# State space: from one pass over all chunks per state to one pass over all states per chunk, with the scan's factor in PSUM

## The chip, the cores and the metric

The kernel runs on one core of a Trainium2 chip. It is one program in which five engines work side by side, each through its own list of instructions in order, and wait for one another through semaphores: TensorE (PE, matrix products into PSUM), VectorE (DVE), ScalarE (ACT), GpSimd (POOL) and SyncE (SP, transfers). The metric is the device time of one execution in microseconds; less is better.

## What is computed

A stack of seven residual blocks over x of 8 sequences by 256 steps by 128 channels, each behind a layer norm. The change touches the sixth of them, a selective state space. Every other block stays.

```
def _L1_attn_b_ref(u, A_log, W_xdt, b_xdt, W_dt, b_dt, W_B, b_B, W_C, b_C, D):
    A = -jnp.exp(A_log)                                             # 128 channels x 16 states
    x_dt = jnp.einsum('btd,rd->btr', u, W_xdt) + b_xdt
    dt = jax.nn.softplus(jnp.einsum('btr,dr->btd', x_dt, W_dt) + b_dt)
    Bt = jnp.einsum('btd,nd->btn', u, W_B) + b_B
    Ct = jnp.einsum('btd,nd->btn', u, W_C) + b_C
    def step(h, inputs):
        u_t, dt_t, B_t, C_t = inputs
        A_bar = jnp.exp(dt_t[:, :, None] * A[None, :, :])
        B_bar = dt_t[:, :, None] * B_t[:, None, :]
        h = A_bar * h + B_bar * u_t[:, :, None]
        y_t = jnp.sum(h * C_t[:, None, :], axis=-1) + D * u_t
        return (h, y_t)
...
x = x + _L1_ffn_ref(_layernorm(x, axis=-1), ...)                    # product keys
x = x + _L1_attn_b_ref(_layernorm(x, axis=-1), ...)                 # state space
x = x + _L1_ffn_ref(_layernorm(x, axis=-1), ...)                    # product keys
```

## The kernel before, in words

Activations lie with the 128 channels on the partitions and all 2048 positions along the row (`k.xT`, and `k.zT` after the norm). They are worked in four chunks (NC) of 512 positions (CW), two sequences each. One chunk of one of the 16 states (NS) is called a unit here; there are 64.

The function `state_space` has three parts. First the norm (`ln`), the same helper as in every stage. Then a part that forms, for all four chunks, what the recurrence needs: two projections on PE (`project`, L1445 to the 64 rows `xdt`, L1446 to the 32 rows of B and C), a third from `xdt` to the step sizes (L1455), ACT's copies out of PSUM (`rows_in`), three bf16 slices of the B and C rows in `parts` (L1512 on ACT, L1572 on DVE, L1425 on POOL, with the remainder `bc_rest` from L1561 on DVE), and the softplus (`v` and `neg` on DVE, two functions on ACT, then `dt` and `dtu` on DVE). Its chunks overlap, but the loop starts only when all four are done.

Then the loop over units, states outside and chunks inside, as a hardware loop with its first two and last two states written out. A unit passes through all engines: PE spreads its row of B and its row of C over the partitions (L1470, L1476, products with a 0/1 matrix `pick`, into two banks each); ACT copies B to SBUF as `Bs` (L1542) and forms the scan's factor exp(dt A) as `Ab` in SBUF (L1544); POOL forms `Bu` = `Bs` times `dtu` (L1433); DVE runs the recurrence as one scan over 512 positions from `Ab` and `Bu` (L1598, to `h`) and multiplies it by C, which it reads from PSUM (L1602, to `hc`); PE adds `hc` into the chunk's accumulator by a product with the identity (L1486, fp32, two passes). The four accumulators take four banks. `a_now` (L1588, DVE) picks the state's column of A for ACT. Behind the loop DVE adds D times u and the accumulator to x (L1608, L1613).

The order on each engine is the order of the code. Every list is worked strictly in order: an instruction that waits holds up all that stands behind it on its engine.

Of the kernel before, what the change touches and what calls it, by code (L numbers as in the profile page):

```python
# [23 lines left out]
NS, DTR = 16, 64  # L24
PH, NK = 8, 32
# [1341 lines left out]
def state_space(nc, k):  # L1367
# [3 lines left out]
    with ctx:  # L1371
        ln = Norm(k, sem, "ss")
        one = sb("one", [128, 1])
        xdt = sb("xdt", [DTR, 2, CW])
        v, neg = sb("v", [128, 2, CW]), sb("neg", [128, 2, CW])
        dt, dtu = sb("dt", [128, N]), sb("dtu", [128, N])
        bc, bc_rest, bc_mid = sb("bc", [2 * NS, 2, CW]), sb("bc_rest", [2 * NS, 2, CW]), sb("bc_mid", [2 * NS, 2, CW], BF16)
        parts = sb("parts", [6 * NS, N], BF16)
# [3 lines left out]
        h, hc, a_now = sb("h", [128, NC, CW]), sb("hc", [128, NC, CW]), sb("a_now", [128, 2])  # L1382
        set_up, picked, A_step = sem("set_up"), sem("picked"), sem("A_step")
        xdt_mm, xdt_ready, dt_mm, bc_mm, v_ready, neg_ready = sem("xdt_mm"), sem("xdt_ready"), sem("dt_mm"), sem("bc_mm"), sem("v_ready"), sem("neg_ready")
        ex_ready, log_ready, dt_ready, dtu_ready = sem("ex_ready"), sem("log_ready"), sem("dt_ready"), sem("dtu_ready")
        bc_ready, hi_ready, rest_ready, mid_ready, parts_ready = sem("bc_ready"), sem("hi_ready"), sem("rest_ready"), sem("mid_ready"), sem("parts_ready")
        b_mm, c_mm, bs_ready, ab_ready, bu_ready = sem("b_mm"), sem("c_mm"), sem("bs_ready"), sem("ab_ready"), sem("bu_ready")
        h_ready, hc_ready, y_mm, zd_ready, x_done, a_now_ready = sem("h_ready"), sem("hc_ready"), sem("y_mm"), sem("zd_ready"), sem("x_done"), sem("a_now_ready")
        pick_ready, mid_moved, restart = sem("pick_ready"), sem("mid_moved"), sem("restart")

        def wait(e, s, v):
            if not (isinstance(v, int) and v <= 0):
                e.wait_ge(s, v)
# [5 lines left out]
        def every_state(e, step):  # L1399

            step(0, 0)
            step(1, 1)
            with e.Fori(1, NS // 2 - 1) as i:
                step(2 * i, 0)
                step(2 * i + 1, 1)
            step(NS - 2, 0)
            step(NS - 1, 1)

        with nc.Block() as block:
            @block.gpsimd  # L1410
            def _(e):
                e.memset(one[:, :], 1.0).then_inc(set_up, 1)
                e.wait_ge(set_up, 1)
                e.memset(Ab[:, :, :].rearrange("p c (b t) -> p (c b) t", t=T)[:, :, 0:1], 0.0).then_inc(restart, 1)
# [6 lines left out]

                for c in range(NC):
                    u = c % 2
                    e.wait_ge(mid_ready, c + 1)
                    e.tensor_tensor(parts[4 * NS:6 * NS, chunk(c)], bc_rest[:, u, :], bc_mid[:, u, :], ALU.subtract).then_inc(parts_ready, 1)  # L1425
                e.wait_ge(dtu_ready, NC)

                def state(n, s):
                    for c in range(NC):
                        g = n * NC + c  # L1430
                        e.wait_ge(bs_ready, g + 1)
                        wait(e, h_ready, g - NC + 1)
                        e.tensor_tensor(Bu[:, c, :], Bs[:, c, :], dtu[:, chunk(c)], ALU.mult).then_inc(bu_ready, 1)  # L1433
                every_state(e, state)

            @block.tensor
            def _(e):
                ln.pe(e)

                def project(c):  # L1440
                    e.wait_ge(ln.z_ready, NC if c == 0 else c + 1)
                    if c >= 2:
                        e.wait_ge(xdt_ready, c - 1)
                        e.wait_ge(bc_ready, c - 1)
                    e.matmul(k.bank[c % 2][0:DTR, :], k.w_xdtT, k.zT[:, chunk(c)], start=True, stop=True).then_inc(xdt_mm, 1)  # L1445
                    e.matmul(k.bank[4 + c % 2][0:2 * NS, :], k.w_bcT, k.zT[:, chunk(c)], start=True, stop=True).then_inc(bc_mm, 1)  # L1446

                project(0)
                for c in range(NC):
                    if c + 1 < NC:  # L1450
                        project(c + 1)
                    e.wait_ge(xdt_ready, c + 1)
                    if c >= 2:
                        e.wait_ge(v_ready, c - 1)
                    e.matmul(k.bank[2 + c % 2][:, :], k.w_dtT, xdt[:, c % 2, :], start=True, stop=True).then_inc(dt_mm, 1)  # L1455
                e.wait_ge(parts_ready, NC)
                e.wait_ge(mid_moved, NC)
                e.wait_ge(v_ready, NC)
                e.wait_ge(pick_ready, 1)

                def row_of(n):

                    return pick[:, bass.ds(n, 1), :].rearrange("p a m -> p (a m)")


                def spread_b(n, c):

                    wait(e, bs_ready, n * NC + c - 1)
                    n, c = n + c // NC, c % NC
                    e.matmul(k.bank[c % 2][:, :], row_of(n), parts[:, chunk(c)], start=True, stop=True).then_inc(b_mm, 1)  # L1470

                def spread_c(n, c):

                    wait(e, hc_ready, n * NC + c - 1)
                    n, c = n + c // NC, c % NC
                    e.matmul(k.bank[2 + c % 2][:, :], row_of(n + NS), parts[:, chunk(c)], start=True, stop=True).then_inc(c_mm, 1)  # L1476
# [19 lines left out]
            def _(e):  # L1496
# [4 lines left out]
                def rows_in(c):  # L1501
                    u = c % 2
                    e.wait_ge(xdt_mm, c + 1)
                    if c >= 2:
                        e.wait_ge(dt_mm, c - 1)
# [670 lines left out]
```

## Time and profile before

| | |
|---|---|
| time, median of 3 runs | 1392.2 us (1390.47 to 1394.51) |
| the profiled execution: its own time / its span in the trace | 1394.6 us / 1392.5 us |
| state space in the trace, from its first norm product to its last addition | 902.7 to 1083.3 us |
| its first scan, and the end of its last product by C | 939.9 us, 1078.3 us |
| busy over the whole span: PE, DVE, ACT, POOL | 79%, 77%, 45%, 38% |
| granted TensorE clock, mean over the span | 0.803 |

The span goes from the first to the last instruction; the time of the execution has 2.1 us more around it. The granted clock is 1 at TensorE's full 2.4 GHz and 0.5 at 1.2 GHz; a value between is a mixture of the two over a stretch. In the rows further down, times are microseconds from the start of the span; a duration reported for an instruction includes its end, which the next one on the same engine can overlap by about 0.09 us.

### The profile page before, as it was taken

Reading aid. Unit: us, or ns where it says so; the run is one execution under the profiler, and the core shown is the slowest. Engines: PE = TensorE matmul, PEld = TensorE weight load, DVE = VectorE, ACT = ScalarE, POOL = GpSimd, SP = SyncE. Lnnn points to the kernel's source line nnn. Section 1 sums busy time; section 2 is a strip of 40 time slices with the busy share of each in tenths; the row PEclk is TensorE's granted clock in tenths of the full one; section 3 lists DMA queues with packets and bytes.
Section 4 is the critical chain, followed back from the end, with each engine's and each line's share of the span. In section 5 each row is a group of like instructions: output and inputs, shape, how many; then the busy total and the mean of one; then the engine's idle time right before and its main releaser. Section 6 shows DMA issues by size and latency. Waiting matters only on the chain. (4 is left out here: it accounts for less than half of the span.)

```text
span 1392.5 us, 25937 instructions
## 1 busy us (share of the span) xinstructions
PE 1098.5 (79%) x8921; PEld 740.7 (53%) x8921; DVE 1075.0 (77%) x3603; ACT 632.6 (45%) x1048; POOL 531.2 (38%) x459
## 2 busy tenths in 40 slices
PE   6579985788887997454999998866666459998897
PEld 2337762233335773113888888812222148887897
DVE  4649986767528995959989997269999598999981
ACT  4357764144565775343333333165554433333330
POOL 2238984000024993312222222129998122222211
PEclk9789995599998998766677667678999756667777
DMA  7000006222000000000000000000000000000001
GB/s 192 1 0 1 0 1 145 39 47 43 8 0 1 1 0 0 0 0 1 2 2 3 2 2 2 1 0 1 0 0 0 1 1 2 2 2 2 2 2 31
DMA packets 29362, 18.89 MB, mean 14 GB/s; under 512 B 2859, under 2 KB 28220, under 8 KB 29244
## 3 DMA queue, kind: packets, MB, share of 16 engines
q1 hardware_dynamic: 26072, 14.74, 5.2%
q10 hardware_dynamic: 3172, 2.62, 0.6%
q8 instruction: 68, 1.11, 0.3%
q14 instruction: 50, 0.41, 0.1%
HBM read 12.96 MB, written 4.19 MB: 12 GB/s over the span
## 5 line engine op out<-in xcount | busy, mean ns | idle before, releaser
L1739 PE MATMUL psum<-rows,onehot 64*64 64x32 f16 x4096 | 261.5, 296 | 4.8 <-DVE onehot L2053 4.8
L1739 PEld LDWEIGHTS psum<-rows,onehot 64*64 64x64 f16 x4096 | 259.6, 219 | 6.9 <-DVE onehot L2053 5.3
L1927 POOL TENSOR_TENSOR WG<-WG,G 128x1024 f32<-128x1024 f32 x32 | 75.5, 2360 | 361.8 <-DVE share L2033 274.5
L600 POOL TENSOR_TENSOR hl<-h,hcut 128x512 fp32r<-128x512 f32 x128 | 183.6, 1469 | 46.8 <-DVE hcut L130 46.8
L1433 POOL TENSOR_TENSOR Bu<-Bs,dtu 128x512 f32<-128x512 f32 x64 | 133.5, 2113 | 6.9 <-ACT Bs L1542 5.8
L1845 ACT ACTIVATE high_part_of<-psum 128x512 f32<-128x512 f32 x64 | 38.3, 599 | 178.7 <-PE psum L1739 178.7
L1712 PE MATMUL psum<-zT,key_inT 128*64 128x128 f32 x1024 | 79.5, 322 | 42.0 <-ACT sims L1802 25.7
L992 ACT ACTIVATE P<-psum 128x1024 f32<-128x1024 f32 x64 | 65.6, 1024 | 100.7 <-PE psum L1039 100.7
L130 DVE TENSOR_SCALAR hcut<-h 128x512 uint32<-128x512 uint32 x128 | 110.0, 900 | 0.0
L1712 PEld LDWEIGHTS psum<-zT,key_inT 128*64 128x64 f32 x1024 | 71.3, 166 | 61.4 <-ACT sims L1802 39.8
L680 ACT ACTIVATE h<-psum,smallT 128x512 f32<-128x512 f32 x128 | 85.2, 688 | 38.6 <-PE psum L138 38.6
L1144 DVE TENSOR_REDUCE m<-psum 128x2 f32<-128x512 f32 x128 | 81.2, 684 | 24.2 <-PE psum L1018 21.9
L1598 DVE TENSOR_TENSOR_SCAN h<-Ab,Bu 128x512 f32<-128x512 f32 x64 | 95.2, 1488 | 2.8 <-POOL Bu L1433 2.2
L2067 DVE TENSOR_TENSOR WG<-psum,high_part_of 128x512 f32<-128x512 f32 x64 | 42.9, 686 | 62.5 <-ACT high_part_of L1845 62.0
L778 DVE TENSOR_TENSOR h<-psum,h 128x512 f32<-128x512 f32 x128 | 81.9, 680 | 1.4 <-PE psum L628 1.4
L1979 DVE FIND_INDEX8 topi<-tops,sims 128x8 uint32<-128x32 f32 x512 | 83.0, 185 | 0.0
L688 ACT ACTIVATE hh<-hcut 128x512 fp32r<-128x512 f32 x128 | 73.8, 623 | 14.7 <-DVE hcut L130 14.7
L1703 PE MATMUL psum<-M,xn 128*128 128x512 f32 x64 | 55.9, 1025 | 28.8 <-ACT xn L1788 26.2
L1018 PE MATMUL psum<-slots 48*128 48x256 bf16 x256 | 53.4, 323 | 27.6 <-DVE m L1144 18.9
L1054 PE MATMUL psum<-P,Vh 128*32 128x256 f32 x512 | 71.6, 402 | 3.9 <-ACT P L992 2.9
L2053 DVE TENSOR_TENSOR onehot<-low_no,lowT 128x4096 f16<-128x4096 f16 x32 | 71.8, 2284 | 0.0
L1754 PE MATMUL psum<-WG,key_out 64*128 64x128 f32 x1024 | 66.7, 290 | 5.4 <-POOL WG L1927 5.4
(295 smaller groups left out, 2291.7 us busy)
## 6 DMA issues: line engine op xcount, KB each, us to landing
slots<-attention_parts SPq DMA_DIRECT2D x32, 96.0 KB
attention_parts<-parts ACTq DMA_DIRECT2D x18, 128.0 KB, 4.1
slots<-attention_parts SPq DMA_DIRECT2D x32, 64.0 KB
xin<-in_L_attn_a_x_dram SPq DMA_DIRECT2D x4, 256.0 KB, 4.3
w<-in_L_ffn_w_dram SPq DMA_DIRECT2D x1, 1024.0 KB, 5.7
key_out<-in_L_ffn_key_out_dram SPq DMA_DIRECT2D x2, 512.0 KB
slots<-attention_parts SPq DMA_DIRECT2D x32, 32.0 KB
out_dram<-xout SPq DMA_DIRECT2D x4, 256.0 KB, 2.9
```

The costliest lines, as they stand in the source:

```text
L130: return e.tensor_scalar(dst.bitcast(U32), src.bitcast(U32), CUT, CUT, ALU.logical_shift_right, ALU.logical_shift_left)
L600: e.tensor_tensor(hl[:, x % 4, s, :], h[:, x % 4, s, :], hcut[:, x % 4, s, :], ALU.subtract).then_inc(low_ready, 1)
L680: e.activation(h[:, x % 4, s, :], k.bank[j % 4][:, :], ACT.Relu, bias=k.b1[:, j:j + 1]).then_inc(h_ready, 1)
L688: e.activation(hh[:, x % 4, s, :], hcut[:, x % 4, s, :], ACT.Copy).then_inc(hh_ready, 1)
L778: e.tensor_tensor(h[:, x % 4, s, :], k.bank[W0 + x % 2][:, :], h[:, x % 4, s, :], ALU.mult).then_inc(hw_ready, 1)
L1144: e.tensor_reduce(m[:, g // 8, h:h + 2], k.bank[g % 2].rearrange("p (a t) -> p a t", a=2), AX.X, ALU.max)\
L1433: e.tensor_tensor(Bu[:, c, :], Bs[:, c, :], dtu[:, chunk(c)], ALU.mult).then_inc(bu_ready, 1)
L1598: e.tensor_tensor_scan(h[:, c, :], Ab[:, c, :], Bu[:, c, :], 0.0, ALU.mult, ALU.add).then_inc(h_ready, 1)
L1712: mm = e.matmul(k.bank[A0 + t % 2][r * LOW:(r + 1) * LOW, j * 128:(j + 1) * 128], k.key_inT[:, (4 * t + j) * LOW:(4 * t + j + 1) * LOW], k ...
L1739: mm = e.matmul(k.psum[half, O0 + n // 16, (n % 16) * 2 * HI:(n % 16 + 1) * 2 * HI], onehot[half, a, :, n], rows[half, :, :, a * OW + n], ...
L1927: e.tensor_tensor(WG[:, :, half], WG[:, :, half], G[:, :, half], ALU.mult).then_inc(wg_ready, 1)
L1979: i = e.max_index(topi[:, w, t * PH + h, :], tops[:, w, t * PH + h, :], sims[:, t, g:g + NK])
```

## The change

The loop is turned round: chunks outside, 16 states inside, all 64 units written out, with no hardware loop. Only chunk 0's rows and steps are formed ahead of it. Those of chunk c+1 are formed inside chunk c, at fixed states n: PE's three projections behind states 5, 6 and 8, ACT's parts of it ahead of 6, 7, 9 and 11, DVE's ahead of 8, 10 and 13, POOL's ahead of 10. The addition of D times u (`skip`) stands ahead of state 14, the addition of a chunk's accumulator (`add`) ahead of state 2 of the next chunk, the last one behind the loop.

ACT writes the factor into two PSUM banks in place of four SBUF buffers, so it may be two units ahead of the scan, not four; DVE's scan reads it from there. The two banks come from the accumulators: two at a time are needed now. `Bs`, `Bu` and `hc` stay four deep (RING). ACT takes the column of A straight from `k.A`, so `a_now` goes. ACT copies B of unit g+1 before it forms the factor of unit g.

```diff
-        Bs, Ab, Bu = sb("Bs", [128, NC, CW]), sb("Ab", [128, NC, CW]), sb("Bu", [128, NC, CW])
+        Bs, Bu = sb("Bs", [128, RING, CW]), sb("Bu", [128, RING, CW])
+        B_BANK, C_BANK, A_BANK, Y_BANK = 0, 2, 4, 6
...
             @block.tensor
-                project(0)
-                for c in range(NC):
+                def rows_x(c):
+                    if c >= 2:
+                        e.wait_ge(x_done, c - 1)
+                    if c == 1:
+                        e.wait_ge(bc_ready, 1)
+                    e.matmul(rows_bank(c)[0:DTR, :], k.w_xdtT, k.zT[:, chunk(c)], start=True, stop=True).then_inc(xdt_mm, 1)
+                def rows_bc(c):
+                    if c:
+                        e.wait_ge(xdt_ready, c + 1)
+                    e.matmul(rows_bank(c, 1)[0:2 * NS, :], k.w_bcT, k.zT[:, chunk(c)], start=True, stop=True).then_inc(bc_mm, 1)
+                def steps(c):
+                    e.wait_ge(xdt_ready, c + 1)
...
+                e.wait_ge(ln.z_ready, 1)
+                rows_x(0)
+                rows_bc(0)
+                steps(0)
...
+                for g in range(UNITS):
+                    c, n = g // NS, g % NS
+                    if g + 3 < UNITS:
+                        spread_b(g + 3)
+                    if g + 2 < UNITS:
+                        spread_c(g + 2)
+                    e.wait_ge(hc_ready, g + 1)
+                    e.matmul(k.bank[Y_BANK + c % 2][:, :], k.ident[:, :], hc[:, g % RING, :], start=(n == 0),
+                             stop=(n == NS - 1)).then_inc(y_mm, 1)
                     if c + 1 < NC:
+                        if n == 5:
+                            rows_x(c + 1)
+                        if n == 6:
+                            rows_bc(c + 1)
+                        if n == 8:
+                            steps(c + 1)
...
             @block.scalar
+                def x_in(c):
+                    e.wait_ge(xdt_mm, c + 1)
+                    wait(e, dt_mm, c)
+                    e.activation(xdt[:, :], rows_bank(c)[0:DTR, :], ACT.Identity, bias=k.vec(V_BXDT)[0:DTR, :]).then_inc(xdt_ready, 1)
...
+                def factor(g):
+                    c, n = g // NS, g % NS
+                    e.wait_ge(dt_ready, c + 1)
+                    wait(e, h_ready, g - 1)
+                    e.activation(after_first(k.bank[A_BANK + g % 2][:, :]), after_first(dt[:, c % 2, :]), ACT.Exp,
+                                 scale=k.A[:, n:n + 1]).then_inc(ab_ready, 1)
...
+                for g in range(UNITS):
+                    c, n = g // NS, g % NS
                     if c + 1 < NC:
-                        rows_in(c + 1)
-                    softplus(c)
...
-                        e.activation(after_first(Ab[:, c, :]), after_first(dt[:, chunk(c)]), ACT.Exp,
-                                     scale=a_now[:, s:s + 1]).then_inc(ab_ready, 1)
-                every_state(e, state)
+                        if n == 6:
+                            x_in(c + 1)
+                        if n == 7:
+                            bc_in(c + 1)
+                        if n == 9:
+                            mid_in(c + 1)
+                        if n == 11:
+                            softplus(c + 1)
+                    if g + 1 < UNITS:
+                        b_in(g + 1)
+                    factor(g)
...
             @block.vector
+                for g in range(UNITS):
+                    c, n = g // NS, g % NS
+                    if c and n == 2:
+                        add(c - 1)
                     if c + 1 < NC:
...
+                        if n == 8:
+                            rest(c + 1)
+                        if n == 10:
+                            steps_in(c + 1)
+                            middle(c + 1)
+                        if n == 13:
+                            steps_out(c + 1)
+                    if n == 14:
+                        skip(c)
+                    e.wait_ge(ab_ready, g + 1)
+                    e.wait_ge(bu_ready, g + 1)
+                    wait(e, hc_ready, g - 1)
+                    e.tensor_tensor_scan(h[:, g % 2, :], k.bank[A_BANK + g % 2][:, :], Bu[:, g % RING, :], 0.0,
+                                         ALU.mult, ALU.add).then_inc(h_ready, 1)
+                    e.wait_ge(h_ready, g + 1)
+                    e.wait_ge(c_mm, g + 1)
+                    wait(e, y_mm, g - RING + 1)
+                    e.tensor_tensor(hc[:, g % RING, :], k.bank[C_BANK + g % 2][:, :], h[:, g % 2, :], ALU.mult).then_inc(hc_ready, 1)
+                add(NC - 1)
```

The order on ACT before, from the last chunk's part of the rows to the first units of the loop:

```order
L1522 ACTIVATE bc_mid<-bc_rest 32x512
L1524 ACTIVATE neg<-neg 128x512
L1526 ACTIVATE neg<-neg,one 128x512
L1542 ACTIVATE Bs<-psum 128x512
L1544 ACTIVATE Ab<-dt,a_now 128x2x255
L1542 ACTIVATE Bs<-psum 128x512
L1544 ACTIVATE Ab<-dt,a_now 128x2x255
```

The order on ACT now, inside chunk 0, from the factor of state 5 to that of state 7 (`psum<-dt,A` is the factor; the copy of B ahead of each factor belongs to the unit after it):

```order
L1543 ACTIVATE psum<-dt,A 128x2x255
L1511 ACTIVATE xdt<-psum,smallT 64x512
L1537 ACTIVATE Bs<-psum 128x512
L1543 ACTIVATE psum<-dt,A 128x2x255
L1516 ACTIVATE bc<-psum,smallT 32x512
L1519 ACTIVATE parts<-bc 32x512
L1537 ACTIVATE Bs<-psum 128x512
L1543 ACTIVATE psum<-dt,A 128x2x255
```

The next chunk's copies out of PSUM, which stood ahead of the whole loop, now stand between the factors of states 5 and 6 and between those of 6 and 7.

The order on PE before, where the rows of the last chunk end and the loop begins:

```order
L1445 MATMUL psum<-zT,smallT 64x512
L1446 MATMUL psum<-zT,smallT 32x512
L1455 MATMUL psum<-xdt,smallT 128x512 x2
L1470 MATMUL psum<-parts,pick 128x512
L1476 MATMUL psum<-parts,pick 128x512
```

The order on PE now, inside chunk 0, around states 5 and 6 (L1471 spreads B, L1477 spreads C, L1492 adds `hc` to the accumulator; L1444 and L1449 are `rows_x` and `rows_bc` of chunk 1):

```order
L1471 MATMUL psum<-parts,pick 128x512
L1477 MATMUL psum<-parts,pick 128x512
L1492 MATMUL psum<-hc,ident 128x512
L1444 MATMUL psum<-zT,smallT 64x512
L1471 MATMUL psum<-parts,pick 128x512
L1477 MATMUL psum<-parts,pick 128x512
L1492 MATMUL psum<-hc,ident 128x512
L1449 MATMUL psum<-zT,smallT 32x512
```

Each of the next chunk's two projections now stands behind an accumulation of `hc`, that of state 5 and that of state 6.

## Rows read from the trace of the kernel before

**Rows 1.** Windows: length, busy us (x instructions) of PE, PEld, DVE, ACT, POOL, clock.

```profile
560.00:598.00 38.00, 15.01 (x20) 5.33 (x20) 34.95 (x34) 9.85 (x12) 12.05 (x10) 0.67 0.00 0
940.00:950.00 10.00, 7.25 (x15) 2.90 (x15) 9.86 (x10) 4.99 (x10) 7.69 (x5) 0.58 0.00 0
1000.00:1040.00 40.00, 27.24 (x75) 8.99 (x73) 39.12 (x44) 22.24 (x38) 39.98 (x19) 1.00 0.00 0
```

**Rows 2.** Tiles Bu and h: duration ns min/median/max, first and last start us.

```profile
L1433 POOL TENSOR_TENSOR Bu<-Bs,dtu x64: 1270/2182/2192, 938.5 to 1072.4; 128x512 f32<-128x512 f32 x64
...
L1598 DVE TENSOR_TENSOR_SCAN h<-Ab,Bu x64: 1214/1501/2206, 939.9 to 1076.3; 128x512 f32<-128x512 f32 x64
L1602 DVE TENSOR_TENSOR hc<-psum,h x64: 691/691/693, 942.2 to 1077.6; 128x512 f32<-128x512 f32 x64
```

**Rows 3.** Timeline, one unit late in the loop: start us, duration us, engine, line.

```profile
1069.30 0.69 DVE L1602 TENSOR_TENSOR hc<-psum,h 128x512 f32<-128x512 f32 x1
...
1070.04 0.39 PE L1476 MATMUL psum<-parts,pick 96*128 96x512 bf16 x1 [0.68 <-DVE hc L1602]
...
1070.27 1.02 PE L1486 MATMUL psum<-hc,ident 128*128 128x512 f32 x2
...
1071.13 0.38 PE L1470 MATMUL psum<-parts,pick 96*128 96x512 bf16 x1
...
1071.55 0.60 ACT L1542 ACTIVATE Bs<-psum 128x512 f32<-128x512 f32 x1 [0.94 <-PE psum L1470]
1072.04 0.71 ACT L1544 ACTIVATE Ab<-dt,a_now 128x510 f32<-128x510 f32 x1
```

**Rows 4.** Timeline, the loop's last unit, the stage's end, the next stage's start.

```profile
1076.33 1.21 DVE L1598 TENSOR_TENSOR_SCAN h<-Ab,Bu 128x512 f32<-128x512 f32 x1
...
1077.58 0.69 DVE L1602 TENSOR_TENSOR hc<-psum,h 128x512 f32<-128x512 f32 x1
1078.18 2.73 DVE L1608 SCALAR_TENSOR_TENSOR zT<-zT,smallT,xT 128x512 f32<-128x512 f32 x4
...
1080.83 2.48 DVE L1613 TENSOR_TENSOR xT<-psum,zT 128x512 f32<-128x512 f32 x4
...
1084.64 3.75 PE L70 MATMUL psum<-xT,centre 128*128 128x512 f32 x4 [5.19 <-PEq L154]
```

**Rows 5.** Timeline, norm's end to the first scan: the rows and steps formed ahead.

```profile
910.63 0.67 ACT L102 ACTIVATE logv<-psum,eps_ln 128x512 f32<-128x512 f32 x1
...
915.31 0.68 ACT L1510 ACTIVATE bc<-psum,smallT 32x512 f32<-32x512 f32 x1 [0.66 <-PE psum L1446]
916.02 0.63 ACT L1512 ACTIVATE parts<-bc 32x512 bf16<-32x512 f32 x1
916.68 0.68 DVE L1561 TENSOR_TENSOR bc_rest<-bc,parts 32x512 f32<-32x512 f32 x1 [3.92 <-ACT parts L1512]
...
919.41 1.07 PE L1445 MATMUL psum<-zT,smallT 128*64 128x512 f32 x2
919.52 0.75 DVE L1563 TENSOR_SCALAR v<-psum,smallT 128x512 f32<-128x512 f32 x1 [2.16 <-PE psum L1455]
...
920.30 0.69 DVE L1565 SCALAR_TENSOR_TENSOR neg<-v 128x512 f32<-128x512 f32 x1
...
921.39 1.12 PE L1455 MATMUL psum<-xdt,smallT 64*128 64x512 f32 x2
921.69 0.72 ACT L1526 ACTIVATE neg<-neg,one 128x512 f32<-128x512 f32 x1
922.32 0.67 ACT L1506 ACTIVATE xdt<-psum,smallT 64x512 f32<-64x512 f32 x1
...
924.06 0.28 DVE L1572 COPY parts<-bc_mid 32x512 bf16<-32x512 bf16 x1
...
925.10 1.52 DVE L1577 TENSOR_TENSOR dtu<-dt,zT 128x512 f32<-128x512 f32 x1
...
939.91 2.21 DVE L1598 TENSOR_TENSOR_SCAN h<-Ab,Bu 128x512 f32<-128x512 f32 x1 [2.23 <-POOL Bu L1433]
```

More of the change, by code:

```diff
@@ L1373, in state_space @@
         one = sb("one", [128, 1])
[L1374 to L1378, printed above, removed]
+        xdt = sb("xdt", [DTR, CW])
+        v, neg = sb("v", [128, CW]), sb("neg", [128, CW])
+        dt, dtu = sb("dt", [128, 2, CW]), sb("dtu", [128, 2, CW])
@@ L1391, in wait @@
+        B_BANK, C_BANK, A_BANK, Y_BANK = 0, 2, 4, 6
+        UNITS = NC * NS
         def wait(e, s, v):
-            if not (isinstance(v, int) and v <= 0):
+            if v > 0:
                 e.wait_ge(s, v)
@@ L1459, in _ @@
[L1459 to L1476, printed above, removed]
@@ L1478, in state @@
-                def state(n, s):
-                    end = isinstance(n, int) and n == NS - 1
-                    for c in range(NC):
-                        if not (end and c + 3 >= NC):
-                            spread_b(n, c + 3)
-                        if not (end and c + 2 >= NC):
-                            spread_c(n, c + 2)
-                        e.wait_ge(hc_ready, n * NC + c + 1)
-                        e.matmul(k.bank[4 + c][:, :], k.ident[:, :], hc[:, c, :], start=isinstance(n, int) and n == 0,
-                                 stop=end).then_inc(y_mm, 1)
@@ L1546, in _, with b_in @@
-                every_state(e, state)
+                    e.activation(neg[:, :], neg[:, :], ACT.Ln, bias=one[:, 0:1]).then_inc(log_ready, 1)
+                def b_in(g):
+                    e.wait_ge(b_mm, g + 1)
+                    wait(e, bu_ready, g - RING + 1)
+                    e.activation(Bs[:, g % RING, :], k.bank[B_BANK + g % 2][:, :], ACT.Copy).then_inc(bs_ready, 1)
+                def factor(g):
[4 more added lines that the diff above has]
+                                 scale=k.A[:, n:n + 1]).then_inc(ab_ready, 1)
@@ L1603, in _ @@
-                column(0, 0)
-                e.wait_ge(restart, 1)
-                every_state(e, state)
-                for c in range(NC):
-                    e.scalar_tensor_tensor(out=k.zT[:, chunk(c)], in0=k.zT[:, chunk(c)], scalar=k.vec(V_D),
-                                           in1=k.xT[:, chunk(c)], op0=ALU.mult, op1=ALU.add).then_inc(zd_ready, 1)
-                for c in range(NC):
-                    e.wait_ge(zd_ready, c + 1)
-                    e.wait_ge(y_mm, (NS - 1) * NC + c + 1)
-                    e.tensor_tensor(k.xT[:, chunk(c)], k.bank[4 + c][:, :], k.zT[:, chunk(c)], ALU.add).then_inc(x_done, 1)
+                e.wait_ge(ln.z_ready, NC)
```

212 lines of the change are left out of this document (100 added, 112 removed).

## Prediction, before the changed kernel was run

> **What bounds the kernel now.** I read the page first: over the whole span no engine is the bound, PE and DVE are both busy for three quarters of it. So the stage that changes has to be read by itself. The windows put a number on its steady part: of 40 us in the loop DVE is busy 39.1 and POOL 40.0, PE 27.2, ACT 22.2, at full clock [rows 1]. DVE and POOL are the pair that sets the loop's pace, so I went to their tiles. `Bu` on POOL takes 2.18 us as a rule but 1.27 at its shortest; the scan takes 1.50 as a rule and 1.21 at its shortest; `hc` takes 0.69 every one of 64 times [rows 2]. The loop's last unit shows which of these belongs to the work: POOL has nothing left to do there, and scan and `hc` need 1078.18 - 1076.33 = 1.85 us [rows 4]. Over the loop a unit takes (1078.18 - 939.91) / 64 = 2.16 us [rows 4, 5]. So 0.31 us of each unit, the scan's extra 0.29 above all, is DVE and POOL shutting each other out. The scan reads two operands from SBUF. `hc` reads one from PSUM and one from SBUF, and never stretches although POOL is always busy: the second SBUF operand is what collides.
>
> Ahead of the loop stand 28.6 us between the norm's last logarithm (ends 911.30) and the first scan (939.91) [rows 5]; behind it 5.1 us of additions, 1078.18 to 1083.31 [rows 4].
>
> **The change, part by part.** The sum is made on the profiled execution (1394.6 us); the median of the runs is 2.4 us lower, and I put the difference on the median.
>
> *The start, -18.6 us.* PE may project chunk 0 as soon as the norm's logarithms are done, and goes on to the steps at once. From 911.35: `rows_x` 1.07, hand-over 0.1, `xdt` 0.67; `rows_bc` is done meanwhile, so `bc` starts about 913.5, its bf16 copy 0.71 later and takes 0.63 (914.85), the remainder 0.68 (915.55), `v` 0.78 to the start of `neg`, `neg` 0.69 (917.0), exponential and logarithm 1.42 (end of `neg` 920.99 to 922.41), `dt` like `neg` 0.69, `dtu` 0.72, `Bu` 1.27 [rows 2, 5]: first scan at about 921.3 in place of 939.9. If PE is at half clock there, 1 to 1.5 us less is gained.
>
> *The factor in PSUM, -19.9 us.* The scan now has the operands of `hc`, one from PSUM and one from SBUF. If it behaves as `hc` does, a unit takes the last unit's 1.85: 64 x 1.85 = 118.4 instead of 138.3. No row shows a scan out of PSUM. Bounds: nothing gained (it still collides), and 0.06 more each (`v`, from PSUM, takes 0.75 against 0.69 of `neg`, from SBUF [rows 5]), which is 3.8 us off the gain. I take the whole gain, since `hc` is the nearest row. POOL's 1.27 and ACT's 0.49 + 0.71 fit into 1.85. No row shows ACT writing PSUM; from `Bs` to `Ab` its 512 columns cost 0.60 to 0.71, and either is hidden in steady state: with two banks the factor follows the scan two units back, and by the hand-overs of [rows 3] (after `hc` 1.14 to the spread of B, 1.56 to `Bs`, 2.05 to the factor, 2.76 to its end) it is 0.8 us early for a scan 3.6 us after that `hc`.
> The Trainium skill (SBUF — State Buffer, "Who interferes with whom") says that DVE instructions with two SBUF inputs shut out GpSimd ones that read SBUF, and those with one don't. By that the term is the 19.9 taken; were the scan an exception it would be 0. The constant 691 ns of `hc` agrees for one form; no row here shows it for the scan.
>
> *Work put into the loop, +10.8 us.* For each of three chunks DVE does remainder 0.59, `v` 0.78, `neg` 0.60, copy 0.31, `dt` 0.72, `dtu` 0.60 (durations of [rows 5] less the 0.09 that the next one overlaps) = 3.6 us. Before, ACT and DVE did this side by side ahead of the loop; now DVE, the busiest engine, pays all of it.
>
> *The end, +1.4 us.* 5.13 go. In the loop four `skip` at 0.68 and three `add` at 0.62 come, and behind it the last accumulation and addition, 0.09 + 0.05 + 1.02 + 0.1 + 0.62 [rows 3, 4]: 6.5 in all.
>
> *New waits, +30.3 us.* This is the term that decides. The list of ACT puts the copy `xdt` of the next chunk between the factors of states 5 and 6; the list of PE puts `rows_x` behind the accumulation of state 5, which waits for `hc` of state 5. So DVE, having finished `hc` of state 5, can't scan state 6 before its factor, which stands behind a copy, which waits for a product that waits for that `hc`. In steps from the end of `hc`: spread of C and accumulation 1.14 (1069.99 to 1071.13), `rows_x` 1.07, hand-over 0.1, `xdt` 0.58, `Bs` 0.49, factor 0.71, hand-over 0.03 = 4.1 [rows 3, 5], where the scan would have started 0.09 before that end: 4.2 us with DVE idle. State 7 has the same ring through `rows_bc`: 1.14 + 1.07 + 0.1 + 0.71 + 0.54 + 0.49 + 0.71 + 0.03 = 4.8, so 4.9 lost. Two smaller ones: `v` ahead of state 10 waits for `steps` behind the accumulation of state 8: 1.14 + 1.12 + 0.05 = 2.3 after that `hc` against 1.76 of DVE's own work, 0.55; and ACT's softplus ahead of factor 11 needs 1.42 + 0.40 + 0.71 + 0.03 = 2.56 from the end of `neg`, against 0.22 + 1.85 on DVE, 0.5. Together 10.1 per chunk, three times. POOL's piece at state 10 has what it needs by then, and waits for nothing that DVE waits for.
>
> *The port again, +2.9 us.* `dtu` takes 1.52 when POOL holds it up [rows 5], 0.83 over 0.69. `dtu` (3) and `skip` (4) read two SBUF operands while POOL is at work two thirds of the time; I take half the cases: 7 x 0.83 / 2, between 0 and 5.8.
>
> *The clock, +9.5 us.* After the wait on its start PE is at half clock, as before (0.58 over 940 to 950 [rows 1]); C, accumulation and B take 1.35 of a unit at full clock [rows 3], so 2.7 at half, more than 1.85: two units, +1.5 (0 to 3). And the new waits leave PE idle: from the end of `rows_x` to the second small wait I count three spreads of B, two of C with accumulation and one projection, 4.1 us of work in 13. In 560 to 598 PE was busy 15.0 of 38 us, 39%, and the granted clock was 0.67: two thirds of the time at the lower level [rows 1]. The second ring and the wait for `steps` have about 2.0 us of PE work on the path each, which doubles there: 2 x 2.0 x 2/3 x 3 chunks = 8 (0 to 12).
> [...]
>
> *The next stage, -1.5 us.* PE idled 5.2 us at the seam and ran the first four centring passes in 3.75 us [rows 4]; two such passes of the accumulation take 1.02 [rows 3]. With about 2 us idle it should stay at full clock: 1.5, at most 1.8.
>
> Sum: -18.6 - 19.9 + 10.8 + 1.4 + 30.3 + 2.9 + 9.5 - 1.5 = +14.9, 1407 us.
>
> **The rivals.** *The clock holds.* PE never stands still for more than 2.3 us between two products in the waits, by my steps. Then the 9.5 fall away: +5.4, 1398. Against it speaks the 0.67 at a higher share.
> *The two rings do not bite (faster).* The place is ACT's wait for `rows_x` and `rows_bc`. If PE or ACT got round it, 27.3 us of waits and the 8 that hang on them go: -20.4, 1372. It decides from the point where the two cost less than 9.1 - 14.9 / 3 = 4.1 us a chunk. For it speaks that ACT has 1 us idle per unit [rows 3]; against it, that both lists are in order and every link has a row.
> *The scan still shuts POOL out.* Then 0.31 a unit stays: +19.9 less what POOL gets done in the waits, about 1426. Against it: `hc`.
>
> **How the numbers follow.** Forecast 0.53, the clock holds 0.25, the rings don't bite 0.13, the scan still collides 0.09. The forecast is the first: 1407; its own range by its bounds is 1400 to 1415. For 8 in 10 I leave out the faster rival and most of the last: 1393 to 1422. A measurement of this kernel can tell about 0.3%, 4.2 us. Slower: the forecast, the collision and most of the second, 0.75; within: the low end of the second, 0.12; faster: 0.13.
>
> **What the profile would show.** Right: the first scan near 921; scans of 1.21 throughout with `Bu` near 1.27; in three chunks DVE idle 4 to 7 us ahead of the scans of states 6 and 7, put down to the factor on ACT, and ACT waiting as long at `xdt` and `bc`; granted clock below 1 in these chunks and 1 in the last; the next stage's first centring under 2.5 us. Wrong: scans still at 1.50; no DVE gap at states 6 and 7; or a scan out of PSUM well over 1.3, which would add a cost per unit that I have set to nothing.

## The result, and the profile after

The changed kernel takes 1405.1 us in the median of 4 runs (1402.9 to 1407.7), the kernel before 1392.2 in 4 runs beside them: a ratio of 1.0093 with a 95% interval of 1.007 to 1.0116. It is slower by 0.9%, clear of the 0.3% that a measurement can tell. The profiled execution after took 1405.7 us, its span is 1403.9 us, 11.4 more than before; granted clock 0.79 over the span, before 0.80.

Where the 11.4 us are: the state-space stage runs from its first ScalarE instruction to the first centring product of the next stage. Before that was 902.69 to 1084.64 (its end in [rows 4]), after it is 900.28 to 1096.50: 181.95 against 196.22, so +14.3. The stages ahead of it, whose code is the same, ended 2.4 us earlier; over the profiles of this study, in all of which that code is the same, this start lies between 897 and 904. From the next stage to the end it is 307.9 before and 307.4 after. So the change is worth +14.3 in its own stage.

The stage's start and end, from the timeline of the changed kernel, in two pieces: the norm's last logarithm and the first scan, then the end of the loop.

```profile
908.22 0.67 ACT L103 ACTIVATE logv<-psum,eps_ln 128x512 f32<-128x512 f32 x1
...
918.91 1.23 DVE L1638 TENSOR_TENSOR_SCAN h<-psum,Bu 128x512 f32<-128x512 f32 x1 [1.57 <-POOL Bu L1433]
...
1092.70 2.02 PE L1492 MATMUL psum<-hc,ident 128*128 128x512 f32 x2 [0.73 <-DVE hc L1643]
1094.84 0.69 DVE L1609 TENSOR_TENSOR xT<-psum,zT 128x512 f32<-128x512 f32 x1 [2.19 <-PE psum L1492]
...
1096.50 3.50 PE L71 MATMUL psum<-xT,centre 128*128 128x512 f32 x4 [1.78 <-PEq L155]
```

From the end of that logarithm to the first scan there are now 10.0 us where there were 28.6 [rows 5]. At the end the last accumulation takes 2.02, twice the 1.02 of [rows 3], and the next stage's first centring passes take 3.50, hardly less than before [rows 4].

The tiles (duration ns min/median/max, first and last start):

```profile
L1433 POOL TENSOR_TENSOR Bu<-Bs,dtu x64: 1261/1268/1276, 917.5 to 1086.8; 128x512 f32<-128x512 f32 x64
L1638 DVE TENSOR_TENSOR_SCAN h<-psum,Bu x64: 1204/1212/1225, 918.9 to 1090.7; 128x512 f32<-128x512 f32 x64
L1643 DVE TENSOR_TENSOR hc<-psum,h x64: 691/692/693, 920.2 to 1092.0; 128x512 f32<-128x512 f32 x64
```

Against [rows 2] the scan has lost its 0.29 and `Bu` its 0.91, in all 64 units: with one operand in PSUM the scan and GpSimd no longer hold each other up. A unit in which nothing else happens takes 1.85 to 1.86 us from scan to scan; before it was 2.16 in the mean.

What was gained there is waited away elsewhere. VectorE's waits over the stage (us in total, times, longest):

```profile
DVE h L1638 <- ACT psum L1543: 33.7, 11, 6.7
...
DVE v L1581 <- PE psum L1455: 4.2, 3, 1.6
```

The scan waits 33.7 us for the factor that ScalarE writes to PSUM. Where, shows VectorE's timeline in chunk 0, from the scan of state 5 on:

```profile
929.06 1.21 DVE L1638 TENSOR_TENSOR_SCAN h<-psum,Bu 128x512 f32<-128x512 f32 x1
930.31 0.69 DVE L1643 TENSOR_TENSOR hc<-psum,h 128x512 f32<-128x512 f32 x1
935.12 1.22 DVE L1638 TENSOR_TENSOR_SCAN h<-psum,Bu 128x512 f32<-128x512 f32 x1 [4.12 <-ACT psum L1543]
936.37 0.69 DVE L1643 TENSOR_TENSOR hc<-psum,h 128x512 f32<-128x512 f32 x1
943.74 1.22 DVE L1638 TENSOR_TENSOR_SCAN h<-psum,Bu 128x512 f32<-128x512 f32 x1 [6.67 <-ACT psum L1543]
945.00 0.69 DVE L1643 TENSOR_TENSOR hc<-psum,h 128x512 f32<-128x512 f32 x1
945.61 0.67 DVE L1576 TENSOR_TENSOR bc_rest<-bc,parts 32x512 f32<-32x512 f32 x1
```

The wait named is for the factor, but ScalarE's rows at the same place show that the factor is not what is slow. ScalarE sits 4.89 and 6.24 us at the two copies of the next chunk's rows, with the factor behind them:

```profile
933.35 0.68 ACT L1511 ACTIVATE xdt<-psum,smallT 64x512 f32<-64x512 f32 x1 [4.89 <-PE psum L1444]
933.93 0.58 ACT L1537 ACTIVATE Bs<-psum 128x512 f32<-128x512 f32 x1
934.41 0.68 ACT L1543 ACTIVATE psum<-dt,A 128x510 f32<-128x510 f32 x1
941.32 0.68 ACT L1516 ACTIVATE bc<-psum,smallT 32x512 f32<-32x512 f32 x1 [6.24 <-PE psum L1449]
```

And TensorE's rows show what these two products wait for, and at what clock they run:

```profile
931.28 1.02 PE L1492 MATMUL psum<-hc,ident 128*128 128x512 f32 x2
932.24 1.07 PE L1444 MATMUL psum<-zT,smallT 128*64 128x512 f32 x2
934.56 0.39 PE L1471 MATMUL psum<-parts,pick 96*128 96x512 bf16 x1 [1.25 <-ACT Bs L1537]
937.12 0.61 PE L1477 MATMUL psum<-parts,pick 96*128 96x512 bf16 x1 [2.17 <-DVE hc L1643]
937.53 1.91 PE L1492 MATMUL psum<-hc,ident 128*128 128x512 f32 x2
939.37 1.91 PE L1449 MATMUL psum<-zT,smallT 128*32 128x512 f32 x2
```

Each projection (L1444, L1449) stands behind the accumulation of `hc` (L1492), and that behind VectorE's `hc` of 930.31 and 936.37. The ring is closed: VectorE waits for ScalarE, ScalarE for TensorE, TensorE for what VectorE finished last. In the second ring accumulation and projection take 1.91 each, the lower level (1.2 GHz), where those of the first took 1.02 and 1.07 at the upper one (2.4 GHz). From scan to scan the two rings take 6.06 and 8.62 us in chunk 0, 6.05 and 8.63 in chunk 1, 6.06 and 8.62 in chunk 2.

The windows (length, busy us and instructions of PE, PEld, DVE, ACT, POOL, clock) of the loop's start, the parts of the first three chunks with the waits, and the last chunk:

```profile
918.90:923.90 5.00, 2.98 (x6) 1.31 (x7) 4.88 (x6) 2.02 (x5) 3.55 (x3) 0.50 0.00 0
931.00:960.00 29.00, 18.81 (x35) 5.82 (x36) 16.43 (x20) 12.76 (x23) 11.16 (x9) 0.70 0.00 1
973.00:1003.00 30.00, 19.30 (x40) 5.75 (x39) 17.17 (x21) 11.96 (x21) 10.24 (x9) 0.77 0.00 1
1017.00:1046.00 29.00, 19.18 (x39) 5.46 (x37) 16.68 (x20) 11.57 (x20) 11.76 (x10) 0.76 0.00 1
1060.00:1092.70 32.70, 24.09 (x64) 7.92 (x64) 32.06 (x36) 17.90 (x31) 19.05 (x15) 1.00 0.00 1
```

In the chunks that prepare a next one VectorE is busy 16.4 to 17.2 of 29 to 30 us, in the last, which prepares none, 32.1 of 32.7 with the clock at 1.00. That is the fastest loop in either kernel; three chunks of four don't get it.

The operations that the change put between the units (mean ns behind the busy time):

```profile
L1603 DVE SCALAR_TENSOR_TENSOR zT<-zT,smallT,xT 128x512 f32<-128x512 f32 x4 | 3.0, 742 | 0.0
...
L1596 DVE SCALAR_TENSOR_TENSOR dt<-v,neg 128x512 f32<-128x512 f32 x4 | 2.7, 684 | 0.3 <-ACT neg L1532 0.3
...
L1576 DVE TENSOR_TENSOR bc_rest<-bc,parts 32x512 f32<-32x512 f32 x4 | 2.7, 672 | 2.0 <-ACT parts L1519 2.0
...
L1589 DVE COPY parts<-bc_mid 32x512 bf16<-32x512 bf16 x4 | 2.0, 494 | 0.1
```

None is stretched here but one copy, that of chunk 0 ahead of the loop (1.12; the three in the loop take 0.28). That will be different as soon as the waits are gone.

### The profile page after: what moved, and what is told of

It is laid out like the page before. It is cut to its first block and busy times, and to the rows that moved or that the text cites. A ratio compares the mean times of both kernels' runs of the same rounds, so it can differ in the third digit from the quotient of the medians.

```text
span 1403.9 us, 25649 instructions
## 1 busy us (share of the span) xinstructions
PE 1115.9 (79%) x8921; PEld 743.8 (53%) x8921; DVE 1054.7 (75%) x3588; ACT 629.5 (45%) x1048; POOL 477.4 (34%) x458
## 3 DMA queue, kind: packets, MB, share of 16 engines
q8 instruction: 69, 1.13, 0.3%
## 5 line engine op out<-in xcount | busy, mean ns | idle before, releaser
L1433 POOL TENSOR_TENSOR Bu<-Bs,dtu 128x512 f32<-128x512 f32 x64 | 80.6, 1268 | 84.4 <-ACT Bs L1537 82.0
L1638 DVE TENSOR_TENSOR_SCAN h<-psum,Bu 128x512 f32<-128x512 f32 x64 | 77.7, 1215 | 35.4 <-ACT psum L1543 33.7
L1492 PE MATMUL psum<-hc,ident 128*128 128x512 f32 x128 | 81.7, 725 | 2.0 <-DVE hc L1643 2.0
L779 DVE TENSOR_TENSOR h<-psum,h 128x512 f32<-128x512 f32 x128 | 81.9, 680 | 1.2 <-PE psum L629 1.2
```

What stands on the lines that cost most here:

```text
L779: e.tensor_tensor(h[:, x % 4, s, :], k.bank[W0 + x % 2][:, :], h[:, x % 4, s, :], ALU.mult).then_inc(hw_ready, 1)
L1433: e.tensor_tensor(Bu[:, g % RING, :], Bs[:, g % RING, :], dtu[:, c % 2, :], ALU.mult).then_inc(bu_ready, 1)
L1492: e.matmul(k.bank[Y_BANK + c % 2][:, :], k.ident[:, :], hc[:, g % RING, :], start=(n == 0), stop=(n == NS - 1)).then_inc(y_mm, 1)
L1638: e.tensor_tensor_scan(h[:, g % 2, :], k.bank[A_BANK + g % 2][:, :], Bu[:, g % RING, :], 0.0, ALU.mult, ALU.add).then_inc(h_ready, 1)
```

## The experiments

The theory: the loss is the two rings, that is the place of the next chunk's projections and of the copies that wait for them in two lists that are worked off in order; the PSUM factor is a gain that they hide. Its rivals: the loss is the VectorE work now inside the loop, or the lower clock. The first four runs shared a chip and the runs of the kernel before (1394.4 us in 13 runs), the last three another (1393.1 in 7). Ratios are to the kernel before; the changed kernel stands at 1.0093.

**Both rings opened.** TensorE gets the three projections earlier, ScalarE comes to its copies later, VectorE's and GpSimd's parts stay. So each copy finds its product done.

```diff
 (TensorE)
-                        if n == 5:
+                        if n == 2:
                             rows_x(c + 1)
-                        if n == 6:
+                        if n == 4:
                             rows_bc(c + 1)
-                        if n == 8:
+                        if n == 6:
                             steps(c + 1)
...
 (ScalarE: x_in stays at 6)
-                        if n == 7:
+                        if n == 8:
                             bc_in(c + 1)
-                        if n == 9:
+                        if n == 10:
                             mid_in(c + 1)
-                        if n == 11:
+                        if n == 13:
                             softplus(c + 1)
```

> The changed kernel (1405.1 us) with the next chunk's pieces formed at other states: on PE the projections behind states 2, 4 and 6 (not 5, 6 and 8), on ACT the copies ahead of states 6, 8, 10 and the softplus ahead of 13 (not 6, 7, 9, 11). Nothing is left out, no instruction is added. Theory of the rings (ACT's copies stand between a factor and the projection that waits for the scan before it): the waits of 4.21 and 6.77 us ahead of the scans of states 6 and 7, the 1.2 to 1.6 ahead of v and the 0.3 ahead of state 11 go, three times: 38 us less, 1367, with every scan 1.85 to 2.6 us behind the one before and PE at full clock from the fourth unit on. Rival, forming the rows inside the loop costs of itself (DVE's added work, PE's added products, the clock): the waits turn up at other states and the time stays above 1390.

Measured: 1379.2 us (1375.5 to 1382.1), ratio 0.9901 [0.9884, 0.9917]. The stage takes 169.2 us, 27.0 less than in the changed kernel, 12.8 less than before. The rings are the loss: without them the change is a gain of 1%. The lower clock is a part of their price and went with them: from the scan of state 4 to that of state 10 of chunk 0 the granted clock is 1.00 here (924.22 to 940.57), in the changed kernel 0.74 (927.20 to 953.01). The scan's waits for the factor fall from 33.7 us to 1.8, and those of `v`, 4.2 in the changed kernel, are gone from the list:

```profile
DVE h L1638 <- ACT psum L1543: 1.8, 6, 0.5
```

But it is 12 us short of what I expected, 11 of them in the stage. VectorE's groups in this run account for most of that:

```profile
L1576 DVE TENSOR_TENSOR bc_rest<-bc,parts 32x512 f32<-32x512 f32 x4 | 5.7, 1430 | 2.0 <-ACT parts L1519 2.0
L1589 DVE COPY parts<-bc_mid 32x512 bf16<-32x512 bf16 x4 | 4.8, 1209 | 0.1
L1596 DVE SCALAR_TENSOR_TENSOR dt<-v,neg 128x512 f32<-128x512 f32 x4 | 4.4, 1090 | 0.3 <-ACT neg L1532 0.3
L1603 DVE SCALAR_TENSOR_TENSOR zT<-zT,smallT,xT 128x512 f32<-128x512 f32 x4 | 4.3, 1071 | 0.0
```

These four, with `neg` (692 to 909) and `dtu` (692 to 928), take together 2.66 us more in the mean of a chunk than in the changed kernel, in all four 10.6 us. In the timeline the long ones start inside a `Bu` of GpSimd's, as the remainder here (932.19) beside the `Bu` of 932.05:

```profile
932.05 1.26 POOL L1433 TENSOR_TENSOR Bu<-Bs,dtu 128x512 f32<-128x512 f32 x1 [1.04 <-ACT Bs L1537]
...
932.19 1.67 DVE L1576 TENSOR_TENSOR bc_rest<-bc,parts 32x512 f32<-32x512 f32 x1
```

In the changed kernel the same remainder, at 945.61, took 0.67 with GpSimd's `Bu` over at 945.70, and `v`, `neg`, the copy and `dt` fell where GpSimd had nothing to do: behind the waits. Lying beside a `Bu` is not enough to be stretched: `v`, which reads PSUM, starts inside one in all three chunks with the rings open and takes its 0.74.

**Only the first ring opened.** Of that edit TensorE's first line alone: `rows_x` at state 2 in place of 5. The second ring stays, and nothing stands still ahead of it.

> The changed kernel with only the first projection moved, behind state 2 in place of 5; ACT's copy of it stays ahead of state 6, all else too. Theory (first ring 4.21 us; the second ring costs 4.9 by its steps and 1.9 more because PE has stood still in the first one and runs at half clock): the first wait goes, the second falls to about 4.9: 3 x (4.2 + 1.9) = 18 less, 1387. Rival, the 6.77 has another cause than the clock: only the first goes, 1392.5, and the wait ahead of state 7 stays at 6.7.

Measured: 1389.4 us (1387.7 to 1393.5), ratio 0.9968 [0.9957, 0.9979]. The first wait is gone; the second is 4.74 us in place of 6.67, in all three chunks:

```profile
935.34 1.22 DVE L1638 TENSOR_TENSOR_SCAN h<-psum,Bu 128x512 f32<-128x512 f32 x1 [4.74 <-ACT psum L1543]
```

TensorE's accumulation and projection ahead of that wait's end run at full clock now, and it is the next accumulation that has fallen to 1.91:

```profile
930.88 1.02 PE L1492 MATMUL psum<-hc,ident 128*128 128x512 f32 x2
931.84 1.05 PE L1449 MATMUL psum<-zT,smallT 128*32 128x512 f32 x2
...
937.75 1.91 PE L1492 MATMUL psum<-hc,ident 128*128 128x512 f32 x2
```

So the first wait's price is its own 4.2 and 1.9 more in the second ring, through the clock. Three times that is 18.4 (4.20 and 1.94 a chunk). The stage gets only 13.1 shorter (183.1 us): of the 18.4 the other intervals give back 6.2, and the end gains 0.9. The waits for `v`, now 5.7 us, are 1.5 of the 6.2. The rest is VectorE work that now meets a `Bu` (the intervals ahead of state 13 take 4.13 in two chunks in place of 3.18, one skip's takes 3.19 in place of 2.52), and units that wait for the factor behind the moved projection (2.11 to 2.40 in place of 1.86) or at the lower clock.

**The factor back in SBUF.** The changed kernel with two SBUF buffers for the factor in place of the two banks, as deep as those; order and waits as in the changed kernel.

```diff
+        Ab = sb("Ab", [128, 2, CW])
...
-                    e.activation(after_first(k.bank[A_BANK + g % 2][:, :]), after_first(dt[:, c % 2, :]), ACT.Exp,
+                    e.activation(after_first(Ab[:, g % 2, :]), after_first(dt[:, c % 2, :]), ACT.Exp,
...
-                    e.tensor_tensor_scan(h[:, g % 2, :], k.bank[A_BANK + g % 2][:, :], Bu[:, g % RING, :], 0.0,
+                    e.tensor_tensor_scan(h[:, g % 2, :], Ab[:, g % 2, :], Bu[:, g % RING, :], 0.0,
```

> The changed kernel with one thing undone: ACT writes the factor into two SBUF buffers, and the scan reads it from there. All orders, waits and depths stay. Theory (two SBUF operands of the scan shut out POOL and are shut out by it): Bu goes from 1.27 back to about 2.1 and the scan from 1.21 to 1.50 wherever units follow each other, some 50 to 60 units at 0.31: 15 to 19 us more, 1420 to 1424. Rival, the shorter unit comes from the order and the depth of the buffers, not from where the factor lies: 1405, scan and Bu as short as now.

Measured: 1433.6 us (1430.6 to 1438.1), ratio 1.0291 [1.0264, 1.0317]. The stage is 26.1 us longer than in the changed kernel. VectorE's scan in this run:

```profile
L1638 DVE TENSOR_TENSOR_SCAN h<-Ab,Bu 128x512 f32<-128x512 f32 x64 | 100.7, 1573 | 34.8 <-ACT Ab L1543 32.7 <-POOL Bu L1433 1.6
```

100.7 us in place of 77.7 is 23.0 of it; the skip connection, `dt` and the remainder, which now collide too (1123, 899 and 890 ns in place of 742, 684 and 672), are 3.3 more. The waits stay (32.7).

**The factor back in SBUF, the rings open.** The two edits together.

> The first experiment (rings open) with the factor in SBUF as in the second. With the waits gone POOL and DVE meet in nearly every unit: 0.31 x 64 = 20 us over the first experiment, 1387 if that comes to 1367. Rival, the two savings overlap (what the waits hide the port hides too): less than 10 us over the first experiment.

Measured: 1403.4 us (1401.3 to 1403.8), ratio 1.0063 [1.0046, 1.008], 24.2 above the run with the rings open; its stage is 22.0 longer. Its scans take 100.2 us in place of 77.7. By the stages the factor in PSUM is worth 26.1 us with the rings and 22.0 without them, more than the 19.9 that I gave it: the scan's mean with two SBUF operands is 1.57 us here, where it was 1.49 in the kernel before. Without the factor in PSUM, forming the rows inside the loop in this order does not pay even with the rings open.

**The skip connection off VectorE.** With the rings open VectorE is the bound, and its operations between the units are paid in full. Here GpSimd does the skip connection in two steps, ahead of its `Bu` of states 4 and 7: `scaled` multiplies zT by D, the new `skip` adds xT.

```diff
 (GpSimd)
+                        if n == 4:
+                            scaled(c)
+                        if n == 7:
+                            skip(c)
...
 (VectorE)
-                    if n == 14:
-                        skip(c)
```

> The kernel of the run with both rings opened (1379.2, at 0.9901 of before), with the skip connection taken from VectorE to GpSimd as two operations. Theory: in that kernel VectorE is busy 35.2 of 36 us in a chunk, so each operation put between its units is on the path at its own length; the skip there took 1.12 in three chunks, the VectorE work of 4 skips is about 4.2 with 0.1 of start each less overlap, so 1375 (0.987). Rival: GpSimd, with two more operations of 1 us or so a chunk, delays Bu or shuts VectorE out of the port, and nothing is gained: 1379.

Measured: 1374.6 us (1369.9 to 1376.0), ratio 0.9868 [0.9852, 0.9885]: as the theory had it. The interval that held the skip, 2.51 to 3.45 us with the rings open, is 1.85 or 1.86 in all four chunks, 4.0 us less in sum. (With the rings open the four skips took 1.12, 0.74, 1.68 and 0.74, not 1.12 in three chunks as the expectation has it; their sum is what it says.)

**The remainder and the copy off VectorE, too.** For the chunks formed inside the loop GpSimd forms the remainder ahead of its `Bu` of state 9, and ScalarE copies the middle part behind `mid_in`.

```diff
 (GpSimd)
+                        if n == 9 and c + 1 < NC:
+                            rest(c + 1)
...
 (ScalarE)
                             mid_in(c + 1)
+                            e.wait_ge(mid_ready, c + 2)
+                            wait(e, c_mm, c * NS)
+                            e.activation(parts[2 * NS:4 * NS, (c + 1) % 2, :], bc_mid[:, :], ACT.Copy).then_inc(mid_moved, 1)
...
 (VectorE)
-                        if n == 8:
-                            rest(c + 1)
                         if n == 10:
                             steps_in(c + 1)
-                            middle(c + 1)
```

> The run before this one, and for the chunks formed inside the loop also the remainder of the B and C rows to GpSimd and the copy of the middle part to ScalarE. In the kernel with both rings opened these two took 1.67 and 1.24 of VectorE in the first chunk. Theory: VectorE is the bound, so 3 times (1.6 + 1.2) and 4 times 1.05 come off: 1379 - 12.6 = 1367 (0.980). Rival: the remainder now sits in GpSimd's line ahead of a Bu and waits for ScalarE's rows, the next scan waits for that Bu, and half is given back: 1373.

Measured: 1365.4 us (1364.0 to 1367.3), ratio 0.9803 [0.9786, 0.9819]. This version beats both kernels, by 2.0% the one before. `Bu` did not suffer for the operations now in its line: 81.9 us in 64 units against 80.6 in the changed kernel and 82.5 with the rings open, and VectorE's scans wait 2.0 us for the factor in the whole stage.

```profile
L1650 DVE TENSOR_TENSOR_SCAN h<-psum,Bu 128x512 f32<-128x512 f32 x64 | 77.7, 1214 | 3.7 <-ACT psum L1562 2.0 <-POOL Bu L1452 1.6
```

**The products twice.** Does the clock fall because TensorE has little to do around the waits, or through the wait itself? In the changed kernel each product that spreads a row of B or C is issued twice into its bank; nothing else is changed.

```diff
+                    e.matmul(k.bank[B_BANK + g % 2][:, :], pick[:, n, :], parts[:, c % 2, :], start=True, stop=True)
                     e.matmul(k.bank[B_BANK + g % 2][:, :], pick[:, n, :], parts[:, c % 2, :], start=True, stop=True).then_inc(b_mm, 1)
...
+                    e.matmul(k.bank[C_BANK + g % 2][:, :], pick[:, n + NS, :], parts[:, c % 2, :], start=True, stop=True)
                     e.matmul(k.bank[C_BANK + g % 2][:, :], pick[:, n + NS, :], parts[:, c % 2, :], start=True, stop=True).then_inc(c_mm, 1)
```

> The changed kernel with every product that spreads a row of B or C issued twice into the same bank (the second overwrites the first with the same values); nothing else. At full clock one costs TensorE 0.22 to 0.24 from start to start, in a unit of 1.85 of which TensorE uses 1.3, so at full clock it hides. If the granted clock fell because TensorE had little to do, the units at 2.28 of the start go to 1.86 (-0.9) and the second wait of a chunk loses its half-clock part (6.67 to 4.8, 3 times): about 1398 (0.9945 of the changed kernel). Rival: the gap of the first wait itself brings the clock down whatever was done around it; then only the start gains and the doubled products, at half clock 0.43 each, stand in the waits' chains: 1405 to 1409.

Measured: 1410.5 us (1409.6 to 1414.4), ratio 1.0121 [1.0104, 1.0137] against 1.0093. The theory under test fell and its rival held. At the start the doubled products do help: the units of 2.28 and 2.29 us are 1.86. In the chunks they don't. VectorE's waits at states 6 and 7 of chunk 0 and TensorE's rows between them:

```profile
938.66 1.22 DVE L1640 TENSOR_TENSOR_SCAN h<-psum,Bu 128x512 f32<-128x512 f32 x1 [4.33 <-ACT psum L1545]
...
947.21 1.23 DVE L1640 TENSOR_TENSOR_SCAN h<-psum,Bu 128x512 f32<-128x512 f32 x1 [6.60 <-ACT psum L1545]
```

```profile
938.11 0.39 PE L1471 MATMUL psum<-parts,pick 96*128 96x512 bf16 x1 [1.26 <-ACT Bs L1539]
938.33 0.38 PE L1472 MATMUL psum<-parts,pick 96*128 96x512 bf16 x1
940.67 0.39 PE L1478 MATMUL psum<-parts,pick 96*128 96x512 bf16 x1 [1.95 <-DVE hc L1645]
...
941.19 1.91 PE L1494 MATMUL psum<-hc,ident 128*128 128x512 f32 x2
```

Four products where there were two, and the accumulation of the second ring is at half clock as in the changed kernel. It takes 1.91 in chunk 1, too; in chunk 2 it takes 1.52 and the projection behind it 1.92, so that the clock falls a little later there. The wait for `v` is 7.4 us in place of 4.2, with the doubled work in front of it. More of the same small products did not hold the clock through these waits.

## Why the prediction was right, step by step

The sign, the mechanism and nearly the size were right: 1407.0 forecast, 1405.1 measured, with the stage at +14.3 where my terms for it give +16.4 (the sum of 14.9 without the -1.5 of the next stage). The terms, from the intervals between scans and the rows above:

| term | predicted | measured | from |
|---|---|---|---|
| the start | -18.6 | -18.6 | 28.6 less 10.0 us, end of the last logarithm to the first scan |
| the factor in PSUM | -19.9 | -19.6 | 64 x (2.16 - 1.855) |
| work put into the loop | +10.8 | +11.6 | 3 x (0.62 + 1.92 + 1.33), intervals that end at states 8, 10 and 13, over 1.855, less the wait of `v` |
| the end | +1.4 | +1.9 | four skips at 0.66, three additions at 0.60, 3.9 us behind the loop, less the 6.4 of before |
| waits of states 6, 7 and 11, of `v`, and the clock | +39.8 | +38.9 | 3 x (4.20 + 6.77 + 0.31) + 4.2 + 0.86 at the start |
| the port again | +2.9 | 0 | skip 741 to 743 ns, `dtu` 691 to 692 |
| the next stage | -1.5 | -0.5 | 307.4 less 307.9, as far as two executions tell |

*The start* came out to the tenth: its links had rows of before and ran within some 0.2 us of them. The first scan was to come at 921.3 and came at 918.9, since the whole stage began 2.4 us earlier.

*The factor in PSUM.* The scan behaves as `hc` did. Of the rivals the one in which it still shuts GpSimd out fell with the tiles, and what it would have cost was tried: 1433.6 with the factor in SBUF, where I had put 1426. The Trainium skill (SBUF — State Buffer, "Who interferes with whom") holds for the scan, too: one operand in SBUF, 1204 to 1225 ns in 64 units; two, 1573 in the mean (the factor back in SBUF).

*Work put into the loop.* Three of its six terms (`v` 0.78, copy 0.31, `dt` 0.72) are distances from start to start and not, as I wrote, durations less 0.09; by that rule the sum would have been 9.7. The 11.6 measured is 3.87 a chunk where I had 3.6.

*The new waits.* The wait of state 6 was worked out at 4.2 and is 4.12 idle, that of state 7 at 4.9 without the clock and is 4.74 where the clock has not fallen (only the first ring opened), 6.67 where it has. State 11 was given 0.5 and took 0.31. The rival in which the rings don't bite was not the case; how far it would have gone is the run with both opened, 1379.2, where I had said 1372.

*The clock.* The total was right, the account of it only in part, so that its size is in part luck. I had two thirds of all work on the path at half clock. The rows show it otherwise: the first ring is at full clock each time, the second at half, with 1.9 lost, and `v` behind it starts late by what TensorE had not yet caught up: 1.19, 1.45 and 1.58 where 0.55 would be due. That is 3 x 1.9 + 2.6 = 8.2, by my count 8. At the start two units cost 0.86, not 1.5. The rival in which the clock holds, 1398, counted on TensorE never standing still for more than 2.3 us; the longest wait in the second ring's rows is 2.17 and the clock fell. The Trainium skill (TensorE: Matmul & The Clock Gate, "HAM oscillation — how this bites in real kernels") describes a kernel whose bursts of products stand between waits for transfers: each burst starts at the lower rate, every time anew. The windows of the three chunks, 0.70, 0.77 and 0.76 against 1.00 in the chunk without rings, agree, although the gaps there are longer than any in these chunks. But not each place was slow. In all three chunks the projection for `v` was back at the upper level (1.12 at 950.02 in chunk 0), and TensorE's longest idle time in these chunks, 2.25 while it waits for `hc` of state 10, left the clock up:

```profile
955.02 0.39 PE L1477 MATMUL psum<-parts,pick 96*128 96x512 bf16 x1 [2.25 <-DVE hc L1643]
955.24 1.02 PE L1492 MATMUL psum<-hc,ident 128*128 128x512 f32 x2
```

*The port again* is the term that was mis-sized, at 2.9 within its bounds of 0 to 5.8. I took it that GpSimd's work falls on VectorE's at random, half the time. In fact it hangs on where the order puts them: in the changed kernel `dtu` and the skip never met GpSimd; with the rings open the inserted operations met it more often than not, and all together lose 10.6 us. The remainder, `neg` and the copy are stretched alike in all three chunks there (1.67 to 1.69, 0.97 to 1.00, 1.24), `dt` in two of three (1.29, 1.70, 0.68), `dtu` in one and the skip in two of four. It is a matter of phase, which a share of GpSimd's busy time doesn't give.

*The next stage.* I said that after 2 us of idle time it would run at full clock. TensorE waited 1.78 us and ran at half, and so did the last accumulation ahead of it (2.02), while the one before that was at the upper level (1.13 at 1090.85). The window from that last accumulation on:

```profile
1092.70:1097.00 4.30, 2.52 (x3) 0.95 (x4) 0.69 (x1) 0.54 (x1) 0.47 (x2) 0.51 0.00 0
```

For this kernel the step was wrong, but the length of the gap does not explain it. With only the first ring opened the same products follow each other with the same idle times, and stay at the upper level:

```profile
1077.68 1.13 PE L1492 MATMUL psum<-hc,ident 128*128 128x512 f32 x2 [0.73 <-DVE hc L1643]
1080.58 1.96 PE L71 MATMUL psum<-xT,centre 128*128 128x512 f32 x4 [1.77 <-PEq L155]
```

Of the eight kernels with the new loop, each with one profile, the four centring passes take 1.95 or 1.96 in three (only the first ring opened, and the two that take work off VectorE) and 3.34 to 3.65 in five, always behind 1.77 or 1.78 of idle time.

What stays open is what sets the moment of the clock's fall. The runs show that a second ring by itself is enough (only the first ring opened: the fall comes within the second, in all three chunks), that small products inside it did not prevent it (the products twice), and that the length of the last idle time does not decide it; nothing finer was tried.

That the whole came out within 2 us is not the merit of every term. The port was put 2.9 too high; the work, the end and the next stage came out 0.5 to 1.0 higher than forecast and make up most of that.

## What to carry to other kernels

When work for the next tile is moved into a loop, look at each engine's list for a copy that waits for a product that itself stands behind the loop's own accumulation: with every list in order, such a pair closes a ring through all engines and costs its whole latency, here 4.2 and 6.8 us a chunk. Breaking it added no instruction here: issue the product a few units earlier and come to the copy a few units later, as the two together did here (-1.9% against the changed kernel). Once no engine waits any more, what stands between the units on the busiest engine is paid in full, collisions included, and can be given to an engine that has room (here a further 1.0%).

## What the runs showed of the hardware that was not expected

- ScalarE writes the factor to PSUM a little faster than to SBUF: 0.68 us against 0.71 for the same 510 elements, in [rows 3] and again in the run with the factor back in SBUF.
- In the changed kernel the clock falls in the same place in every chunk: 1.91 us and 1.91 for the second ring's accumulation and projection in chunk 0, 1.92 and 1.91 in chunk 1. At the stage's end the same products with the same idle times came out at either level: four centring passes in 3.50 us in the changed kernel, in 1.96 with only the first ring opened.
- Whether VectorE's and GpSimd's operations collide is a matter of phase: 0.67 against 1.67 us for the same remainder in two kernels that differ only in where other engines do their part.
- The number of SBUF operands does not tell it for every operation: the bf16 copy reads one, and takes 0.28 us alone and 1.12 to 1.24 beside GpSimd.
